# Moving the expert gates and four delta products within a fused decoder layer

## What was changed

On DVE, `gates` and `gate_mid` move from between the second and the third low part of the first head to behind the fourth; `gated_lo_part`, the first four `ffn_add` and their `ffn_stats` move behind the second head's key minima and spread over its low parts. On ACT, `gates_exp` moves from ahead of the third high part to behind the fourth, and `gated_hi_part` behind `m_hi_part`. On PE, `gated_transpose` moves from ahead of the second key projection to behind its last chunk, and the first four deltas move from between that projection's chunks to behind the second head's first transposes, two ahead of the scores `qk(i, 2)` and two behind them. The gated transposes use bank 5, and the first four deltas banks 2, 3, 2, 3.

```diff
--- before.py
+++ after.py
@@ -38,7 +38,7 @@
     return {"qk": 4, "av": 6 + m, "k": m, "g": 5, "mt": 4 if n < 3 else 7,
             "et": m % 2 if n < 2 else (5, 1, 6, 7)[m] if n == 2 else 6 + m % 2,
             "q": n % 3, "qt": 3 + n % 2, "y": 5 + 2 * (n % 2), "yt": 6,
-            "x2t": (6, 7, 4)[n % 3], "mid": 5, "midt": 3, "gated": 2, "delta": (6, 7, 5, 4)[n % 4]}[stage]
+            "x2t": (6, 7, 4)[n % 3], "mid": 5, "midt": 3, "gated": 5, "delta": (2, 3, 2, 3, 6, 7, 5, 4)[n % 8]}[stage]
 
 
 def products(ffn, rest):
@@ -58,8 +58,8 @@
         return [("et", s, c) for c in cs]
 
     out = [("qk", 0, 0)] + heads("k", 0, 4) + heads("av", 0, 2) + ffn_a + turned(0, 0, 1) + [("qk", 1, 0)]
-    out += midt + [("g", 0, 0)] + turned(0, 2, 3) + ffn_b + heads("k", 1, 4) + heads("mt", 0, 3) + deltas[0]
-    out += heads("av", 1, 2) + turned(1, 0, 1) + [("qk", 2, 0), ("g", 1, 0)] + turned(1, 2, 3)
+    out += midt + [("g", 0, 0)] + turned(0, 2, 3) + heads("k", 1, 4) + heads("mt", 0, 3) + ffn_b
+    out += heads("av", 1, 2) + turned(1, 0, 1) + deltas[0] + [("qk", 2, 0), ("g", 1, 0)] + turned(1, 2, 3)
     out += heads("av", 2, 2) + [("qk", 3, 0)] + heads("k", 2, 4) + heads("mt", 1, 3) + deltas[1]
     out += heads("av", 3, 2) + turned(2, 0, 1) + heads("k", 3, 4) + [("g", 2, 0)] + turned(2, 2, 3)
     out += turned(3, 0, 1) + [("g", 3, 0)] + heads("mt", 2, 3) + turned(3, 2, 3) + heads("mt", 3, 3)
@@ -544,10 +544,8 @@
                         last.then_inc(bank_full[bank_of("yt", q)], 1)
 
             def heads(i, ffn):
-                def with_delta(h, ks):
-
-                    return ([(s, lambda s=s: mt(i, h, s)) for s in range(3)]
-                            + ([(c, lambda k=k: delta(i, [k])) for c, k in zip((1, 2, 3, 3), ks)] if ffn else []))
+                def with_mt(h, more=()):
+                    return [(s, lambda s=s: mt(i, h, s)) for s in range(3)] + (list(more) if ffn else [])
 
                 def turned_first(h):
                     keys_turned(i, h, 0)
@@ -566,18 +564,20 @@
                     mid_transpose(i)
                 qk(i, 1)
                 contexts(i, 0)
-                if ffn:
-                    gated_transpose(i)
                 if not ffn:
                     pe.wait_ge(late_loaded, 16 * 7)
-                kproj(i, 1, with_delta(0, range(0, 4)))
+                kproj(i, 1, with_mt(0, [(3, lambda: gated_transpose(i))]))
                 av(i, 1)
                 turned_first(1)
+                if ffn:
+                    delta(i, range(0, 2))
                 qk(i, 2)
+                if ffn:
+                    delta(i, range(2, 4))
                 contexts(i, 1)
                 av(i, 2)
                 qk(i, 3)
-                kproj(i, 2, with_delta(1, range(4, 8)))
+                kproj(i, 2, with_mt(1, [(c, lambda k=k: delta(i, [k])) for c, k in zip((1, 2, 3, 3), range(4, 8))]))
                 av(i, 3)
                 turned_first(2)
                 kproj(i, 3)
@@ -804,16 +804,17 @@
                 ct_split_hi(i, 2)
                 if ffn:
                     md_copy(i)
-                    gates_exp(i)
                 ct_split_hi(i, 3)
                 tanh(i, 1)
                 et_hi_parts(i, 0, 2)
                 et_hi_parts(i, 0, 3)
+                if ffn:
+                    gates_exp(i)
                 g_scale(i, 0)
-                if ffn:
-                    gated_hi_part(i)
                 gt_copy(i, 0)
                 m_hi_part(i, 0)
+                if ffn:
+                    gated_hi_part(i)
                 exp_keys(i, 1, [0, 1, 2])
                 et_hi_parts(i, 1, 0)
                 exp_keys(i, 1, [3])
@@ -1341,44 +1342,40 @@
                 et_lo_parts(i, 0, 1)
                 if not ffn:
                     late_split()
+                et_lo_parts(i, 0, 2)
+                et_lo_parts(i, 0, 3)
                 if ffn:
                     gates(i)
                     gate_mid(i)
-                et_lo_parts(i, 0, 2)
-                et_lo_parts(i, 0, 3)
                 probs(i, 1)
                 xd_make(i, 2)
                 key_min(i, 1, 0)
-                if ffn:
-                    gated_lo_part(i)
                 key_min(i, 1, 1)
                 cx_mask(i, 0)
-                if ffn:
-                    ffn_add(i, 0)
                 key_min(i, 1, 2)
                 m_add(i, 0)
-                if ffn:
-                    ffn_add(i, 1)
-                    ffn_stats(i, 0)
                 key_min(i, 1, 3)
-                if ffn:
-                    ffn_add(i, 2)
-                    ffn_add(i, 3)
                 m_lo_part(i, 0)
+                if ffn:
+                    gated_lo_part(i)
                 residual(i, 1)
                 et_lo_parts(i, 1, 0)
                 et_lo_parts(i, 1, 1)
+                if ffn:
+                    ffn_add(i, 0)
+                    ffn_add(i, 1)
                 key_sum(i, 1)
                 residual_stats(i, 1)
-                if ffn:
-                    ffn_stats(i, 1)
                 probs(i, 2)
+                if ffn:
+                    ffn_add(i, 2)
+                    ffn_add(i, 3)
                 et_lo_parts(i, 1, 2)
                 et_lo_parts(i, 1, 3)
                 xd_make(i, 3)
                 if ffn:
-                    ffn_stats(i, 2)
-                    ffn_stats(i, 3)
+                    for k in range(4):
+                        ffn_stats(i, k)
                 residual(i, 2)
                 residual_stats(i, 2)
                 probs(i, 3)
```

More of the change, by code:

```diff
@@ L811, in heads @@
                 et_hi_parts(i, 0, 3)
+                if ffn:
+                    gates_exp(i)
                 g_scale(i, 0)
+                gt_copy(i, 0)
+                m_hi_part(i, 0)
                 if ffn:
                     gated_hi_part(i)
-                gt_copy(i, 0)
-                m_hi_part(i, 0)
                 exp_keys(i, 1, [0, 1, 2])
@@ L1351, in heads @@
                 key_min(i, 1, 0)
+                key_min(i, 1, 1)
+                cx_mask(i, 0)
+                key_min(i, 1, 2)
+                m_add(i, 0)
+                key_min(i, 1, 3)
+                m_lo_part(i, 0)
                 if ffn:
                     gated_lo_part(i)
-                key_min(i, 1, 1)
-                cx_mask(i, 0)
+                residual(i, 1)
+                et_lo_parts(i, 1, 0)
+                et_lo_parts(i, 1, 1)
                 if ffn:
                     ffn_add(i, 0)
-                key_min(i, 1, 2)
-                m_add(i, 0)
-                if ffn:
                     ffn_add(i, 1)
-                    ffn_stats(i, 0)
-                key_min(i, 1, 3)
+                key_sum(i, 1)
+                residual_stats(i, 1)
+                probs(i, 2)
                 if ffn:
@@ L1366, in heads @@
                     ffn_add(i, 3)
[L1367 to L1372, removed]
-                if ffn:
-                    ffn_stats(i, 1)
-                probs(i, 2)
                 et_lo_parts(i, 1, 2)
```

## The program it belongs to

```
x = layernorm(x + causal_sigmoid_attention(x))            # 4 heads of 512
x = layernorm(x + linear_cross_attention(x, ctx))         # 8 heads of 64: softmax over keys,
                                                          # context = kh @ vh, out = context @ qh, then Wo and a norm
# low-rank experts, per token:
logits = x @ router_w.T                                   # 4 experts
gates  = softmax over the two largest logits, 0 elsewhere
mid    = einsum('tf,erf->ter', x, A)                      # 4 experts of rank 16
delta  = sum over experts of gate * (mid @ B) * LORA_SCALE
x = layernorm(x + delta)
```

## The kernel as it stood

| what | before |
|---|---|
| median of 3 runs | 2740.32 us (2739.36 to 2741.2) |
| the profiled execution | 2738.28 us, span 2736.6 us |
| PE busy | 2478.8 us (91%) |
| PE weight loads busy | 2125.1 us (78%) |
| DVE busy | 2139.2 us (78%) |
| ACT busy | 1463.3 us (53%) |
| POOL busy | 1093.3 us (40%) |
| chain of work that ended last, by engine | PE 61%, DVE 18%, ACT 12%, issue 8%, POOL 1% |

### Its profile

The page is one execution under the profiler, slowest core; times in us unless marked ns, Lnnn a source line. Parts: engine busy times, 40 slices in busy tenths (PEclk is TensorE's granted clock), DMA queues, the critical chain, the costliest instruction groups (busy, mean ns, idle before and its releaser), DMA issues.

```text
span 2736.6 us, 50448 instructions
## 1 busy us (share of the span) xinstructions
PE 2478.8 (91%) x15298; PEld 2125.1 (78%) x15298; DVE 2139.2 (78%) x4444; ACT 1463.3 (53%) x4802; POOL 1093.3 (40%) x864
## 2 busy tenths in 40 slices
PE   4999989989998999989999899998998999899995
PEld 3887877878777787877878778787787877778784
DVE  6687877877788787877878778777787778878775
ACT  2473744727356373653737547374472735637363
POOL 4251532525345162442615425153352534516241
PEclk8999999999999999999999999999999999999998
DMA  5020221202112110121202212021120211211000
GB/s 195 32 81 14 86 70 63 86 27 84 53 63 88 67 63 33 63 93 63 78 17 86 70 63 86 11 87 67 63 86 29 84 51 63 88 67 64 31 32 32
DMA packets 51404, 176.33 MB, mean 64 GB/s; under 512 B 5024, under 2 KB 5152, under 8 KB 46752
## 3 DMA queue, kind: packets, MB, share of 16 engines
q1 hardware_dynamic: 51104, 172.70, 17.5%
HBM read 139.13 MB, written 33.55 MB: 63 GB/s over the span
## 4 chain that ended last, share of the span: by engine, by line
PE 61%; DVE 18%; ACT 12%; issue 8%; POOL 1%; DMA 0%; DVEq 0%; ACTq 0%; SPq 0%; POOLq 0%
PE bank L351 14%; PE bank L353 13%; PE bank L352 13%; PE bank L373 6%; PE bank L362 3%; ACT e_buf L733 3%; PE bank L395 2%; PE bank L486 2%; PE bank L512 2%; DVE xa L1161 2%; PE bank L542 2%; DVE t_part L1111 1%; ACT ybuf L773 1%; DVE e_buf L1238 1%; ACT e_buf L661 1%
## 5 line engine op out<-in xcount | busy, mean ns | idle before, releaser
L351 PE MATMUL bank<-ct_part,t_part 128*128 128x256 f32 x1024 | 324.9, 317 | 102.5 <-DVE t_part L1111 102.5
L733 ACT ACTIVATE e_buf<-bank,qmin 128x64 f32<-128x64 f32 x1024 | 311.7, 333 | 172.3 <-DVE e_buf L1238 172.2
L351 PE MATMUL bank<-m_part,t_part 128*128 128x256 f32 x1024 | 313.4, 306 | 32.3 <-DVE t_part L1286 31.6
L942 POOL TENSOR_TENSOR e_buf<-e_buf,qrden 128x512 f32<-128x512 f32 x256 | 270.4, 1059 | 127.2 <-DVE qrden L1253 120.1
L353 PE MATMUL bank<-ct_part,t_part 128*128 128x256 f32 x1024 | 305.2, 298 | 0.0
L352 PE MATMUL bank<-ct_part,t_part 128*128 128x256 f32 x1024 | 305.0, 298 | 0.0
L351 PEld LDWEIGHTS bank<-ct_part,t_part 128*128 128x128 f32 x1024 | 210.5, 206 | 112.6 <-DVE t_part L1111 100.1
L353 PE MATMUL bank<-m_part,t_part 128*128 128x256 f32 x1024 | 289.1, 282 | 0.0
L352 PE MATMUL bank<-m_part,t_part 128*128 128x256 f32 x1024 | 288.9, 282 | 0.0
L672 ACT ACTIVATE t_part<-bank 128x512 fp32r<-128x512 f32 x256 | 149.8, 598 | 257.1 <-PE bank L353 227.7
L927 POOL TENSOR_TENSOR xv<-xa,vb 128x512 f32<-128x512 f32 x128 | 165.7, 1310 | 289.4 <-PE bank L373 277.8
(11 more groups left out here) (149 smaller groups left out, 7452.2 us busy)
## 6 DMA issues: line engine op xcount, KB each, us to landing
xt_buf<-in_xt SPq DMA_DIRECT2D x64, 512.0 KB, 5.1
raw<-in_ctx SPq DMA_DIRECT2D x64, 512.0 KB, 5.9
xa<-in_x SPq DMA_DIRECT2D x64, 512.0 KB, 4.1
raw<-in_ctxt SPq DMA_DIRECT2D x64, 512.0 KB, 3.3
out<-x SPq DMA_DIRECT2D x32, 1024.0 KB, 4.0
vb<-in_bv_v SPq DMA_DIRECT2D x1, 1024.0 KB, 7.5
x<-in_bt SPq DMA_DIRECT2D x1, 1024.0 KB, 8.9
x<-in_art SPq DMA_DIRECT2D x1, 544.0 KB, 7.8
```

Source lines behind the costliest of these rows:

```text
L351: mm(dst, stat(HI), mov(HI), start=first, stop=False)
L733: one = activation(e_buf[:, o + h * LD:o + (h + 1) * LD], bank("q", s)[:, h * LD:(h + 1) * LD], ACT.Exp, bias=qmin[:, s % 2, h:h + 1], sca ...
L942: tt(v, v, qrden[:, n % 2, :].unsqueeze(2).to_broadcast([P, LH, LD]), ALU.mult).then_inc(q_norm, 1)
```

## Timing with the edit

The kernel now needs 3.1% less time.

The changed kernel takes 2655.72 us (median of 4 runs, 2655.0 to 2655.87) against 2739.84 us before (4 runs); the ratio is 0.9693, with a 95% interval of 0.9676 to 0.9709. That is 84.1 us less, 5.6 us for each of the 15 rounds that hold gates between the heads.

What follows compares the result with a forecast made beforehand. TensorE was taken to set the end, held up by VectorE where the change acts. Per round 6.2 - 0.4 - 0.6 = 5.2 us, over 15 rounds 78 us: 2740 - 78 = 2662 us, range 2640 to 2694 us.

Steps and rivals of the forecast that it cites:

- The first head's contexts fall from 13.06 us to about 6.85 us a round.: On TensorE, the first head's contexts lose the 4.70 us wait and slow stretch behind it, removing 6.2 us a round.
- Some 1.0 us a round comes back, 0.4 us at the mask of the third context product and 0.6 us at the second delta.: New TensorE waiting: 0.4 us for the delayed mask, about 0.6 us at the second delta, which needs bank 3.
- The gates could keep their 8.5 us and give all back.: VectorE's gates keep 8.5 us, delaying minima, mask and low parts; all 6.2 us return, near 2755 us; chance slower 0.03.

## Looking back

### Why the prediction was right

The kernel got faster because TensorE no longer waits 4.70 us in each round for a low part that stood behind the experts' gates on VectorE, and no longer runs slowly right behind that wait: in the round that was read, the first head's contexts (from the transposes of its keys to the last product with the turned context) fell from 13.06 us to 6.90 us. With the gates alone put back into the changed kernel it took 2762.54 us instead of 2655.72 us; with the gates alone moved in the kernel before it took 2679.43 us instead of 2739.8 us. The predicted time was 2662 us with a range of 2640 to 2694 us, the measured one 2655.72 us. One term of the sum came out by luck: the gates became shorter in their new place, which the prediction did not foresee (third point).

- *The first head's contexts fall from 13.06 us to about 6.85 us a round.* Right: 6.90 us, 6.16 us removed. Of these 4.70 us are the wait. The other 1.46 us go with the clock: in the 4.50 us behind the wait, the kernel before was granted 0.62 of full speed, and the contexts of the changed kernel 1.00 (the rows stand below).
- *Some 1.0 us a round comes back, 0.4 us at the mask of the third context product and 0.6 us at the second delta.* Right in kind and nearly in size. From the end of the first head's contexts to the start of the second head's, with the same work in it, the round took 14.80 us before and takes 16.04 us after, 1.24 us more. The wait at the second delta is 0.54 us. At the mask the third context product starts at 1031.26, just as the mask ends on VectorE at 1031.21, with 0.54 us since the matmul before it where the matmuls in that row follow at 0.23 us, so about 0.3 us. The remaining 0.4 us lie in several steps of under 0.2 us each.
- *The gates could keep their 8.5 us and give all back.* This way of being wrong did not come true, and the reason was not in the prediction: it read the 8.5 us as the gates' own length. They were mostly GpSimd's. In the kernel before, a subtraction of 8 elements lasted 2.07 us and a multiplication 1.96 us, each ending within 0.02 us of a GpSimd instruction of 2.37 us that ran beside it. With GpSimd kept away and nothing moved, at the cost of leaving out most of GpSimd's low parts for half of the turned context, the gates took 2.9 us, TensorE's 4.70 us waits were gone and the kernel took 2639.15 us. So the order on VectorE cost 4.70 us only together with what GpSimd ran in the same stretch. In the changed kernel GpSimd has finished its two subtractions before the gates begin; one step of the gates is held there (1.24 us for two instructions that took 0.26 us before), and the gates take 3.9 us in all. This was luck for the prediction: VectorE works without a gap from the gates to the mask, so gates as long as before, 8.7 us and not 3.9 us, would have made the mask 4.8 us later and the wait there about 5 us instead of 0.3 us, and most of the 6.16 us would have been lost. That is an estimate; no run shows it.
- *Nothing was forecast for the rest of the round.* This is the term that was missing. In the round that was read, the time from the second head's contexts to the end of the round (the next round's first transposes of the experts' middle) fell from 136.41 us to 135.28 us, 1.13 us. A second slow stretch, in the fourth head's contexts, cost 1.55 us before and is gone there; a new wait of 0.47 us at the scaled context of the fourth head takes part of it back. Over the whole loop this slow stretch was there in 14 of the 15 rounds before and is there in 5 of 15 after.

The sum of the round that was read: -6.16 + 1.24 - 1.13 gives -6.05 us; the short stretch ahead of the first head's contexts is 0.03 us longer, and the round fell by 6.02 us, from 167.06 us to 161.04 us. Averaged over the 15 rounds, 5 of them with the slow stretch, it fell from 166.77 us to 161.25 us, 5.52 us, or 82.8 us in all; the forecast was 5.2 us a round.

The clock, from the busy time by stretch of the kernel before (us, then busy us and count of PE, PEld, DVE, ACT and POOL, granted clock as a share of 2.4 GHz, DMA share, GB/s); the first row is right behind the 4.70 us wait, the others are the fourth head's wait and what follows it:

```profile
1053.80:1058.30 4.50, 4.48 (x25) 4.48 (x26) 2.08 (x6) 0.00 (x0) 0.00 (x0) 0.62 0.34 117
1111.30:1114.80 3.50, 0.98 (x11) 0.77 (x9) 3.50 (x3) 1.03 (x2) 3.50 (x2) 1.00 0.14 59
1114.80:1119.50 4.70, 4.70 (x24) 4.19 (x22) 3.14 (x7) 0.87 (x2) 0.70 (x1) 0.64 0.64 233
```

and of the changed kernel, the same three places:

```profile
1021.40:1026.10 4.70, 4.63 (x39) 4.46 (x38) 2.96 (x7) 1.27 (x3) 4.37 (x3) 1.00 0.00 0
1080.40:1083.90 3.50, 0.98 (x11) 0.77 (x8) 3.50 (x3) 1.03 (x2) 3.50 (x2) 1.00 0.12 52
1083.90:1087.00 3.10, 3.10 (x23) 2.79 (x22) 3.02 (x7) 0.87 (x2) 0.67 (x1) 1.00 0.50 211
```

The fourth head's stretch has the same waits ahead of it in both kernels (3.50 us with 0.98 us of matmuls), and only the kernel before falls to the level of 1.2 GHz behind them in this round. What decides that was not settled: with the gates alone moved the second slow stretch was there in 12 of 15 rounds, with GpSimd kept away in 11, with the gates put back in 14, while TensorE's wait for the low part ahead of it was the same in all five kernels (37.7 or 37.8 us in 15 waits). The extra gain is therefore measured, and that it comes with the clock is seen, but not why it comes with this order more than with the others.

### What to carry to other kernels

When tiny vector instructions sit in front of something the matrix engine needs, look at the duration of each one: a microsecond or two for 8 elements meant here that another engine held it, which shows when it ends together with that engine's instruction, and the remedy can be a better place or a quieter neighbour. Take the wait off first, then count what the displaced work waits for in its new place; here the moved deltas and transposes cost 22.7 us without the moved gates, and with them brought 23.7 us, because TensorE then no longer waited 2.12 us a round for the gates. A wait of several microseconds on the matrix engine is worth more than its length where slower matmuls follow it, here 6.16 us for 4.70 us.

### What the runs showed of the hardware

Two of VectorE's instructions with two tensors from SBUF lasted until a GpSimd instruction with SBUF inputs ended: 2.07 and 1.96 us for work that took 0.17 us when GpSimd was idle, ending within 0.02 us of GpSimd's own 2.37 us instructions. The reciprocal in the same stretch, with one SBUF tensor, took 0.17 us and was not held; nor was, in the changed kernel, a low part with one input in PSUM and one in SBUF, 0.69 us at 1021.90 beside GpSimd's subtraction from 1020.81 to 1023.20.

The Trainium skill, in "SBUF — State Buffer", section "SBUF: two separate sides", says of the port pair that VectorE and GpSimd share: "The shared pair is an exclusive lock, not a bandwidth split", held for the whole instruction, and names VectorE's instructions with two SBUF inputs, against a GpSimd instruction that reads SBUF, among those it concerns. By that rule the subtraction would be held and the reciprocal not, and the trace agrees, with 2.07 us against 0.17 us.

TensorE's granted clock fell from 2.4 GHz to 1.2 GHz right behind the 4.70 us wait: over the next 4.50 us, in which the engine was busy for 4.48 us, it was 0.62 of full speed in the mean. Without that wait, in the changed kernel and with GpSimd kept away, no such stretch is left in the contexts of the first head.

The Trainium skill, in "TensorE: Matmul & The Clock Gate", section "What's actually happening", says that the default state is throttled and that activity releases the throttle. By that rule a long wait costs more than itself, and the trace agrees, with 1.46 us beside the 4.70 us; the second slow stretch, which came in 5 to 14 of 15 rounds behind the same waits, shows that the waits right ahead of a stretch do not foretell it by themselves.
